# Eight-core transformer chain: first norm of three batches moved beside the second attention, and three orders changed

### What is the reference?

```python
x = x + 0.5 * L0_ffn(layernorm(x))      # expert choice, 8 experts            stage a
x = x + L0_attn(layernorm(x))           # 16 heads of 8, residual added       stage b
x = x + 0.5 * L0_ffn(layernorm(x))      #                                     stage c
x = x + 0.5 * L1_ffn(layernorm(x))      # 1 shared + top 2 of 8 experts       stage d
x = x + L1_attn(layernorm(x))           # the block below                     stages ec, em
x = x + 0.5 * L1_ffn(layernorm(x))      #                                     stage f

def L1_attn(tokens):
    A = softmax((q k^T - scale * distance, masked) / sqrt(8)) @ v
    y = ln(tokens + A @ Wo + bo) * g1 + be1
    z = relu(y @ W1 + b1) @ W2 + b2
    return ln(z + y) * g2 + be2
```

### Which lines change?

Five parts.

1. For the first three batches, the second attention now turns its own result, projects it (`TURN_AT`, `WO_AT` are slots), adds the residual and takes the first norm; the norm kept from the attention's start is the residual. `bo` and `be2` are added there by POOL.
2. Stage em does that for the last batch only. Its MLP starts with batch 0 at once; `b2` enters as a matmul of one row; gain and bias are folded into two DVE operations per tile in place of three.
3. In both attentions, POOL zeroes the first key buffer behind the first rows' norm, and the second behind the other rows' rstd.
4. In stage a, POOL's third weight split waits until `places` is done on DVE.
5. In both token-choice stages, ACT rounds the turned x for the experts before it copies it for the router, and PE computes the logits between and behind the halves of the first up-projection; four warming matmuls go.

```diff
 # token_choice (PE, then ACT)
-            route(0)
-            keep_warm(pe, T, ps_h[:, 0, :], 4)
-            route(1)
             for m in range(NU + 1):
                 if m < NU:
-                    up(m)
+                    up(m, None if m else route)   # route(half) behind each half
...
             for u in range(UNITS):
                 act.wait_ge(s_tp, u + 1)
+                act.activation(xh[:, u * UW:(u + 1) * UW], ps_g[:, u, :], ACT.Copy).then_inc(s_xh, 1)
+            for u in range(UNITS):
+                act.wait_ge(s_xl, u + 1)
                 act.activation(xT[:, u, :], ps_g[:, u, :], ACT.Copy).then_inc(s_xT, 1)
-                act.activation(xh[:, u * UW:(u + 1) * UW], ps_g[:, u, :], ACT.Copy).then_inc(s_xh, 1)
 # attention
+    TURN_AT, WO_AT = (45, 61, 70), (46, 62, 72)
...
 # DVE
+            def add_rows(m):
+                dve.wait_ge(sem["wo"], m + 1)
+                dve.wait_ge(sem["biased"], m + 1)
+                sums1 = kept["xn"][:, m * CH:(m + 1) * CH, :]
+                dve.tensor_tensor(sums1, ps_o[:, 1, 0:CH * D]..., sums1, ALU.add).then_inc(sem["sum1"], 1)
+                dve.wait_ge(sem["sum1"], m + 1)
+                for c in range(CH):
+                    ins = dve.bn_stats(st1[:, c, :], sums1[:, c, :])
+                chain1(ins)
+            def variance(m):   # seven operations of 128x2
...
+            def centre(m):     # (sum - mean) * g1, two tiles
+            def scale(m):      # * rstd + be1, two tiles, into result
...
+                for after, step in ((1, add_rows), (2, variance), (4, centre), (5, scale)):
+                    if (m := early_at(s, WO_AT, after)) is not None:
+                        step(m)
 # POOL
-            zero_keys(0)
             layernorm_rstd(pool, T, tmp, sem["var"], sem["rstd"], FIRST)
-            zero_keys(1)
+            pool.wait_ge(sem["xn"], 1)
+            zero_keys(0)
             layernorm_rstd(pool, T, tmp, sem["var"], sem["rstd"], REST, 1)
+            zero_keys(1)
             zero_keys(2)
 # PE
+            def turn_result(m):
+                pe.wait_ge(sem["stored"], 2 * m + 2)
+                pe.wait_ge(sem["oT"], quads_before(TURN_AT[m], 0))
+                for c in range(CH):
+                    ins = pe.transpose(ps_o[:, 0, c * P:(c + 1) * P], result[:, m * CH + c, :], ident[:, :])
+                ins.then_inc(sem["a_turned"], 1)
+            def project_result(m):
+                pe.wait_ge(sem["aT"], m + 1)
+                pe.wait_ge(sem["oT"], quads_before(WO_AT[m], 1))
+                for c in range(CH):
+                    ins = pe.matmul(ps_o[:, 1, c * D:(c + 1) * D], aT[:, c * P:(c + 1) * P], kept["wo"][:, :], ...)
+                ins.then_inc(sem["wo"], 1)
 # project_and_mlp (PE order; DVE order)
             turn(0)
+            turn_result()
             for u in range(NU + 1):
                 if u < NU:
                     up(u)
+                if u == 0:
+                    project_result()
                 if u + 1 < NU:
                     turn(u + 1)
                 if u:
                     down(u - 1)
...
-            for first, second in ((sum1, norm1), (sum2, norm2)):
-                for u in range(NU + 1):
-                    if u < NU:
-                        first(u)
-                    if u:
-                        second(u - 1)
+            sum1(LAST)
+            norm1(LAST)
+            for u in range(NU + 1):
+                if u < NU:
+                    sum2(u)
+                if u:
+                    norm2(u - 1)
 # expert_choice (POOL)
             for e in early_split:
+                if e == len(early_split) - 1:
+                    pool.wait_ge(s_at, BATCH)
                 split_rounded(pool, ahead["buffers"], e)
                 split_rest(pool, ahead["buffers"], e)
```

More of the change, by code:

```diff
@@ L364, in route, with up @@
                 ins.then_inc(s_lg, 1)
-            def up(m):
+            def up(m, between=None):
                 e, i = divmod(m, UNITS)
@@ L380, in up @@
                     ins.then_inc(s_up[half], 1)
+                    if between:
+                        between(half)
             def turn_gates():
@@ L529, in _, with attention @@
                 dve.tensor_tensor(x[:, ts, :], ps_g[:, i, :].rearrange("p (t d) -> p t d", d=D), x[:, ts, :], ALU.add).then_inc(s_added, 1)
-def attention(nc, tag, T, W, dist, result, residual, beside=None):
+def attention(nc, tag, T, W, dist, result, residual, beside=None, kept=None):
     x, mean, rstd, ident, cols, sel = T["x"], T["mean"], T["rstd"], T["ident"], T["cols"], T["sel"]
@@ L568, in out_at, with early_at, quads_before @@
         return n if n is not None and n >= NUNITS - 2 else None
+    def early_at(s, slots, after=0):
+        return slots.index(s - after) if kept and s - after in slots else None
+    def quads_before(slot, odd):
+        return max(q + 1 for q in range(NQUADS) if q % 2 == odd and q * HG + PV_AT < slot)
     def half(n):
@@ L574, in attention, with rows_of @@
         n_ = Names(nc, ctx, tag)
-        xn = n_.sb("xn", [P, CH, D])
+        xn = n_.sb("xn", [P, CH, D]) if kept is None else None
+        def rows_of(m):
+            return xn if kept is None else kept["xn"][:, m * CH:(m + 1) * CH, :]
         xT = n_.sb("xT", [P, SEQ])
@@ L590, in attention @@
         rs = n_.sb("rs", [P, G * CH * HG])
-        on = n_.sb("on", [P, CH, HEADS, HD])
+        on = n_.sb("on", [P, CH, HEADS, HD]) if residual else None
+        if kept:
+            aT = kept["aT"]
+            st1, mv1, rs1 = n_.sb("st1", [P, CH, 6]), n_.sb("mv1", [P, CH, 3]), n_.sb("rs1", [P, EARLY, CH])
         ps_s = n_.ps("ps_s", [P, 2, CH, SEQ])
@@ L667, in divide @@
                     sums = bcast(rs[:, g * CH * HG:(g + 1) * CH * HG], HD).rearrange("p (c h) d -> p c h d", c=CH)
-                    dst = on[:, :, g * HG:(g + 1) * HG, :]
-                    if not residual:
+                    if residual:
+                        dst = on[:, :, g * HG:(g + 1) * HG, :]
+                    else:
                         dst = result[:, m * CH:(m + 1) * CH, g * HG * HD:(g + 1) * HG * HD].rearrange("p c (h d) -> p c h d", d=HD)
@@ L695, in rest_of_projection @@
                 ins.then_inc(sem["c_lo"], 1)
+            chain1 = Chain(dve, sem["own1"])
+            one, two, three_ = (mv1[:, :, i] for i in range(3)) if kept else (None, None, None)
+            def add_rows(m):
+                dve.wait_ge(sem["wo"], m + 1)
+                dve.wait_ge(sem["biased"], m + 1)
+                sums1 = kept["xn"][:, m * CH:(m + 1) * CH, :]
+                dve.tensor_tensor(sums1, ps_o[:, 1, 0:CH * D].rearrange("p (c d) -> p c d", c=CH), sums1, ALU.add).then_inc(sem["sum1"], 1)
+                dve.wait_ge(sem["sum1"], m + 1)
[3 more added lines that the diff above has]
+            def variance(m):
+                dve.tensor_tensor(one, st1[:, :, 1], st1[:, :, 4], ALU.add)
+                dve.tensor_tensor(three_, st1[:, :, 1], st1[:, :, 4], ALU.subtract)
+                chain1(dve.tensor_tensor(two, st1[:, :, 2], st1[:, :, 5], ALU.add))
+                dve.tensor_scalar(one, one, 0.5, None, ALU.mult)
+                dve.scalar_tensor_tensor(three_, three_, 0.25, three_, ALU.mult, ALU.mult)
+                chain1(dve.tensor_scalar(two, two, 1.0 / D, EPS, ALU.mult, ALU.add))
+                dve.tensor_tensor(two, two, three_, ALU.add).then_inc(sem["var1"], 1)
+            def centre(m):
+                for c in range(CH):
+                    ins = dve.scalar_tensor_tensor(kept["xn"][:, m * CH + c, :], kept["xn"][:, m * CH + c, :], mv1[:, c, 0:1], kept["g1"][:, :], ALU.subtract, ALU.mult)
+                chain1(ins)
+            def scale(m):
+                dve.wait_ge(sem["pow1"], m + 1)
+                for c in range(CH):
+                    ins = dve.scalar_tensor_tensor(result[:, m * CH + c, :], kept["xn"][:, m * CH + c, :], rs1[:, m, c:c + 1], kept["be1"][:, :], ALU.mult, ALU.add)
+                chain1(ins)
             layernorm_stats(dve, T, st, tmp, sem["stats"], sem["var"], FIRST)
@@ L741, in add_output, with add_bias @@
                 pool.tensor_tensor(xs, xs, on[:, :, :, :].rearrange("p c h d -> p c (h d)")[:, :, part], ALU.add).then_inc(sem["scaled"], 1)
+            def add_bias(m, rows, bias):
+                rows = rows[:, m * CH:(m + 1) * CH, :]
+                pool.wait_ge(sem["x_turned"], m + 1)
+                return pool.tensor_tensor(rows, rows, bias[:, :].unsqueeze(1).to_broadcast([P, CH, D]), ALU.add)
             def zero_keys(b):
                 pool.memset(kz[b][:, :, :, :].bitcast(F32), 0.0).then_inc(sem["zeroed"], 1)
+            layernorm_rstd(pool, T, tmp, sem["var"], sem["rstd"], FIRST)
+            pool.wait_ge(sem["xn"], 1)
             zero_keys(0)
-            layernorm_rstd(pool, T, tmp, sem["var"], sem["rstd"], FIRST)
+            layernorm_rstd(pool, T, tmp, sem["var"], sem["rstd"], REST, 1)
             zero_keys(1)
```

(90 more changed lines are left out.)

20 lines of the change are left out of this document (11 added, 9 removed).

### What did one profiled run look like?

How to read it: one execution, slowest core, us unless ns; L and a number is a source line. 1 busy time by engine, 2 the same in 40 slices (tenths; PEclk the granted TensorE clock), 3 DMA queues, 4 the chain that set the end, 5 groups by cost and what they waited for, 6 DMA issues and landing times. The chain is left out here.

```text
span 647.0 us, 9953 instructions; the slowest of 8 cores (636.5 to 647.0 us)
## 1 busy us (share of the span) xinstructions
PE 553.4 (86%) x3512; PEld 459.2 (71%) x3512; DVE 476.1 (74%) x1130; ACT 371.6 (57%) x558; POOL 156.6 (24%) x150
## 2 busy tenths in 40 slices
PE   4199977999972999899999968999995859999996
PEld 3099956777652998777888846788874747888885
DVE  3858957777637388669999966676755886888885
ACT  2159614776631575487887723666653407777774
POOL 4936935010034245100001943000002520000000
PEclk9999958999975799799999988999999869999999
DMA  7402200110000000134523000010100000212101
GB/s 193 132 5 66 66 2 16 33 33 19 18 0 0 2 2 2 32 100 135 131 83 123 0 1 17 21 30 18 34 1 2 1 1 9 92 34 64 33 33 34
DMA packets 27944, 26.19 MB, mean 40 GB/s; under 512 B 4095, under 2 KB 21139, under 8 KB 27894
## 3 DMA queue, kind: packets, MB, share of 16 engines
q1 hardware_dynamic: 27894, 25.54, 14.2%
HBM read 21.27 MB, written 0.59 MB: 34 GB/s over the span
## 5 line engine op out<-in xcount | busy, mean ns | idle before, releaser
L647 DVE CUSTOM_DVE_ANT_0 ec_sums<-ec_ps_s,k_within 128x256 f32<-128x256 f32 x128 | 48.2, 420 | 22.6 <-PE ec_ps_s L777 22.4
L641 DVE TENSOR_REDUCE b_mx<-b_ps_s 128x2 f32<-128x512 f32 x64 | 43.1, 687 | 18.3 <-PE b_ps_s L777 18.2
L938 ACT ACTIVATE ec_pT<-ec_ps_t 128x512 f32<-128x512 f32 x64 | 38.1, 598 | 29.7 <-PE ec_ps_t L799 28.5
L938 ACT ACTIVATE b_pT<-b_ps_t 128x512 f32<-128x512 f32 x64 | 37.8, 596 | 21.3 <-PE b_ps_t L790 20.6
L432 ACT ACTIVATE f_h<-f_ps_h 128x1024 f32<-128x1024 f32 x36 | 36.7, 1027 | 18.4 <-PE f_ps_h L261 18.0
L432 ACT ACTIVATE d_h<-d_ps_h 128x1024 f32<-128x1024 f32 x36 | 36.6, 1026 | 13.0 <-PE d_ps_h L261 12.8
L442 ACT ACTIVATE d_hh<-d_h 128x1024 fp32r<-128x1024 f32 x36 | 37.4, 1057 | 7.4 <-DVE d_h L487 7.2
L442 ACT ACTIVATE f_hh<-f_h 128x1024 fp32r<-128x1024 f32 x36 | 38.0, 1061 | 4.6 <-DVE f_h L487 4.3
L790 PE MATMUL b_ps_t<-b_qm,b_kz 128*128 128x256 f32 x128 | 36.1, 318 | 3.3 <-DVE b_qm L655 2.0
L496 DVE TENSOR_TENSOR f_hl<-f_h,f_hh 128x1024 fp32r<-128x1024 f32 x32 | 38.8, 1221 | 0.1
L496 DVE TENSOR_TENSOR d_hl<-d_h,d_hh 128x1024 fp32r<-128x1024 f32 x32 | 38.1, 1229 | 0.3
(11 more groups left out here) (517 smaller groups left out, 1743.1 us busy)
## 6 DMA issues: line engine op xcount, KB each, us to landing
k_rawstack<-in_L_ffn_w SPq DMA_DIRECT2D x12, 256.0 KB, 3.4
k_rawstack<-in_L_ffn_routed_up SPq DMA_DIRECT2D x8, 256.0 KB, 2.8
k_rawstack<-in_L_ffn_routed_down SPq DMA_DIRECT2D x8, 256.0 KB, 3.9
d_gates_wide<-gate_rows SPq DMA_DIRECT2D x8, 256.0 KB, 4.6
d_xT<-gate_rows SPq DMA_DIRECT2D x8, 256.0 KB, 3.8
f_gates_wide<-gate_rows SPq DMA_DIRECT2D x8, 256.0 KB, 3.4
f_xT<-gate_rows SPq DMA_DIRECT2D x8, 256.0 KB, 3.4
b_kz<-b_ks SPq DMA_DIRECT2D x28, 64.0 KB, 2.0
```

Of the source, the lines that this page charges most:

```text
L641: ins = dve.tensor_reduce(mx[:, u, :], ps_s[:, head % 2, :, :], AX.X, ALU.max)
L647: ins = dve.tensor_tensor_reduce(sums[:, head % 2, c, :], ps_s[:, head % 2, c, :], dist["within"][:, c, :], 1.0, LOWEST, ALU.add, ALU.max, ...
L938: act.activation(pT[:, head % (QUADS * HG), :, :], ps_t[:, head % 2, :, :], ACT.Exp, scale=SM_SCALE).then_inc(sem["probs"], 1)
```

### What were the times without the change?

| | |
|---|---|
| time, median of 3 | 649.15 us (647.12 to 651.22) |
| the profiled execution's own time | 648.81 us |
| its span, slowest core (all cores) | 647.0 us (636.5 to 647.0) |
| PE / DVE / ACT / POOL busy | 86% / 74% / 57% / 24% |
| stage b starts, stage ec starts | about 88 us, about 382.7 us |
| stage em starts, stage f starts | about 494 us, about 528 us |

### What happened to the run time?

Faster: a run takes 0.76% less time than it did.

The changed kernel takes 643.57 us (median of 6, 641.82 to 644.75), the kernel before, timed beside it, 648.56 us (647.12 to 651.22). The ratio is 0.9924, 95% interval 0.9900 to 0.9949: 5 us faster, about half of what was forecast. The profiled execution has spans of 633.1 to 640.0 us over the cores, in place of 636.5 to 647.0.

A forecast was written before the change was run, and what follows sets the result against it. No engine was taken to bound the whole; DVE's norms bound stage em, PE after the change. Terms -10 + 2 - 4.4 - 2.5 + 4.6 = -10.3 us gave 638.8 us; predicted 639.0, range 634 to 644.

The forecast's parts named there:

- 10 saved in the projection and MLP stage: Stage em: DVE's norms take 33.6 us; with one unit's first norm left there, PE sets the pace, about 23.5 us.
- 4.4 by zeroing key buffers later: Opening chain of each attention: two DVE operations stretched by POOL's memset, 1.24 and 1.79 us, shrink; 2.2 us saved each.
- 2.5 by a later weight split: Stage a: a DVE operation of 2.26 us ends with POOL's third split; moving the split gives about 2.5 us.
- 2 for norms moved into the attention: Second attention: three projections and norms mostly hide in DVE's idle time; 2 us charged for delayed maxima and PSUM waits.
- 4.6 for later router logits: Two token-choice stages: up-projection halves ahead of the last logits delay logits and GELU by about 2.3 us each.
- PE is saturated from then on: Token-choice stages: PE has no idle time after the delayed logits and GELU, so the loss is 4.6 us in two stages.
- slow case: Insertions stall the attention's slots some 4 us each, gaps before GELU cost 5 us per stage, em regains 7: about 651.
- PE's share: Stage em: each unit costs PE about 4.6 us, two products of 1.95 us plus small work; four take some 18.5.
- The filling ahead and the last norms behind: Stage em: about 5 us of filling and of the last norm stand around PE's four units.
- DVE's string of 33.6 us: Stage em before the change: DVE's string of norms, from 493.96 to 527.5 us, while PE mostly waits.
- The one operation of 2.26 us: Stage a: a DVE operation that ends with POOL's third split; moving the split gives about 2.5 us.

### Why the forecast had the direction and half the size

The forecast was 639 us, from a sum of -10.3 us: 10 saved in the projection and MLP stage, 4.4 by zeroing key buffers later, 2.5 by a later weight split, against 2 for norms moved into the attention and 4.6 for later router logits. Measured were 643.6 us, -5.0 us. Each of these five effects was there with its sign, but three terms came out 9 us worse than forecast (logits 3.8, the stage 3.7, the moved norms 1.7), two came out 2.8 us better, and 1.1 us came from a stage with no change, which is spread. That the time lies near the upper end of the range of 634 to 644 and not above it is luck: without those 2.8 and 1.1 us it would be some 647.5. A gain within 1% had been given a chance of 0.20.

- **Main cause of the outcome.** The new order of the router's logits in the two token-choice stages gives back more than half of what the rest gains. With it alone undone the kernel takes 635.9 us: the other parts are worth 12.7 us against the kernel before, this one costs 7.7. First, the logits come 2.3 to 2.8 us later, and softmax, Exp, table load and first GELU (3.3 us behind the last logits' start in either order) follow them. This step of the forecast, put at 2.3 us in each stage, was right. Second, and missing in the sum: PE, which has its up-projection done too early, then idles 3.5 us in place of 0.6, and its granted clock falls from 1.00 to 0.50, in both stages and on all eight cores. Some ten matmuls run at 0.43 us each in place of 0.23, and stage f needs 2.4 us more behind its first GELU. With 12 idle-filling matmuls in that gap and nothing else changed the kernel took 640.3 us, and stage f's 2.4 us fell to 0.5. The forecast held that PE is saturated from then on, and named the gap only in its slow case. (That case said 651 us; its own terms, 12 us for the three moved norms and 10 for two gaps against 7, 4.4 and 2.5 saved, add up to some 657.)
- **The projection and MLP stage: "10 us saved", 6.3 were.** The step that failed is PE's share: four units of "about 4.6 us", 18.5 in all, were put at two products of 1.95 us each and 0.7 for turning, bias and projection. PE took 22.6 us on core 2 from the first up-projection to the last down-projection. A steady unit is 4.95 us, because the one-row bias matmuls cost PE 0.61 us a tile, 4.9 us in eight tiles, and because the first up-projection ran at the lower clock, 3.0 us in place of 1.9. (On three of the eight cores it took 2.0, PE's part 21.1 and the stage 27.2 us.) The filling ahead and the last norms behind took 6.2 us where 5 were forecast. (Against this, the saving was counted from DVE's string of 33.6 us, and the stage lasted 34.5.) With the bias added by POOL in place of PE, a unit fell to 3.73 us, the stage from 28.2 to 24.3 and the kernel to 639.4 us. So the bias matmuls cost about 4 us of a stage that PE paces with them and without.
- **The moved norms: charged 2 us, they cost 3.7.** The steady slots took 1.6 us, though DVE had idle time there. The other 2.1 us are in the attention's tail, for which the forecast had no term: there the third batch's turning, copy and projection stand between the last output products on PE (1.3 us by the trace), and DVE's last step of the norm stands ahead of the next stage (0.8 us). With all norms put back into the later stage, slots and tail were 83.2 and 14.6 us again.
- **The zeroing: -4.4 us expected, -5.2 by the openings** (2.0 in the first attention, 3.2 in the second; 2.2 each were forecast). In the second, the stretched operations had also kept PE idle for 3.0 us, and its granted clock then fell to 0.50 on seven of eight cores; with 0.87 us of idle time it stays at 1.00. The one core whose clock had not fallen took 11.4 us for that opening before, the others 12.2 to 13.3, so by that core about 1.1 of the 3.2 us are the clock, which the forecast had not counted. With the old order of zeroing alone put back the openings were 11.0 and 12.4 us in place of 9.2, and the kernel took 1.1% more.
- **The third weight split: -2.5 us expected, -4.5 in stage a.** The one operation of 2.26 us fell to 0.23, as forecast, but so did one of 0.99 ahead of it, and the eight operations that make the places, behind it, took 4.97 in place of 6.53 us. Over six kernels with the late split and two with the early one the gain is about 4.2 us. The step read one stretched operation, not the string of them under POOL's two.

For the last two the Trainium skill, page "SBUF — State Buffer", section "Who interferes with whom", gives the rule: DVE and GpSimd share one port pair, a DVE operation with two SBUF inputs is held by a GpSimd one that reads SBUF, but not by one that only writes, and `tensor_scalar` in a two-port mode is held by either. The trace agrees on both sides: under a memset, which only writes, the `TENSOR_SCALAR` of 128x2 took 1.24 us in place of 0.17, while the `TENSOR_TENSOR` just ahead of it, under the same memset, kept its 0.16; under POOL's subtraction, which reads, a `TENSOR_TENSOR` of 128x64 took 2.26 in place of 0.23.

### What carries over to other kernels?

Work that starts a long latency chain (logits, softmax, a table load, a first activation) goes ahead of bulk work that only waits for the chain's end; bulk work then fills the wait, and if PE would still idle some microseconds, a few idle-filling matmuls are cheaper than the clock it loses. When a stage changes its pacing engine, cost everything new on that engine anew, small operations first: the same bias cost the stage 4 us on PE and nothing that shows on POOL. POOL work that nobody awaits belongs behind DVE's short dependent strings, and it is the whole string that it stretches.

### What did the runs show of the hardware that was not expected?

- A gap of 3.5 us on PE brought the granted clock from 1.00 to 0.50 on all eight cores, in both stages that have it, and it came back some microseconds of matmuls later (0.64 in the window of 534 to 538 us, 1.00 from 538 on core 2); the gaps of 0.60 us of the kernel before and of 0.65 behind the filling matmuls didn't. Gaps of 3.00 us at the opening of the second attention of the kernel before did on seven cores and not on the eighth.
- A one-row f32 matmul (1x128 by 128) in front of a group of eight full ones took 0.42 us until the next began, where two of the full ones take 0.22 in the kernel without it (16 in 1.78 us); a whole unit went from 3.73 to 4.95 us for two of them, 0.61 each. Whether this is the change of the row count or the broadcast weight was not tried.
